# Guards folded into the ratios, scales by halves, other orders on all engines, and 22 constant products on TensorE

## The chip, the cores and the metric

The kernel runs on one core of one Trainium2 chip. The metric is device time in microseconds (us) for one execution of the whole program. The core's engines run side by side and meet only at semaphores: TensorE (PE in the profile, its weight loads PEld), VectorE (DVE), ScalarE (ACT), GpSimd (POOL), and SyncE (SP), which here only issues DMAs.

## The reference

Two layers over `x` of 4 batches by 256 tokens by 256 features, cut to what matters:

```python
def _smooth_quant_linear(x, w):
    amax_x = jnp.max(jnp.abs(x), axis=0)
    amax_w = jnp.max(jnp.abs(w), axis=0)
    s = jnp.sqrt(jnp.maximum(amax_x, EPS) / jnp.maximum(amax_w, EPS))
    s = jnp.maximum(s, EPS)
    xs, ws = x / s, w * s
    x_scale = jnp.maximum(jnp.max(jnp.abs(xs), axis=-1, keepdims=True), EPS) / QMAX
    w_scale = jnp.maximum(jnp.max(jnp.abs(ws), axis=-1, keepdims=True), EPS) / QMAX
    x_q = jnp.clip(jnp.round(xs / x_scale), -QMAX, QMAX)
    w_q = jnp.clip(jnp.round(ws / w_scale), -QMAX, QMAX)
    return x_q @ w_q.T * x_scale * w_scale.T
...
x = x + tanh(g_xattn) * (silu(gate) * up through two such linears, per batch)   # gate, up: one linear of 2*128 outputs
x = x + tanh(g_ffn) * moe(layernorm(x))
# moe: top-1 gate over E = 8 experts, capacity 128 of 1024 tokens each;
#      expert e: gelu(rows @ w1[e]) @ w2[e], w1 256x1024, w2 1024x256, float32
```

`EPS` is 1e-6 and `QMAX` 127. Inputs are float32; each expert's `w1` and `w2` are 1 MB each.

## The kernel before

It is written engine by engine. Each engine's program is a list of calls of small helpers (`turn_w(0)`, `scale1(1, 0)`, and so on, the first argument the batch or the expert), written out by hand, and every helper begins with its semaphore waits. An engine takes its list strictly in order, so a wait that isn't over holds all that stands behind it. Nothing else sets the order.

**The front** handles the four batches `b`, each with one pair of PSUM banks `bk[b]`. VectorE makes the layer norm's statistics (`bn`, `aggr`, `var`), GpSimd the root by a power (`rstd1`, `shift1`), ScalarE the normed rows (`norm1`; batch 3 is GpSimd's). TensorE turns weights and rows (`turn_w`, `turn_x`). VectorE takes column maxima (`amax_w`, `amax_x`, `amax1` for both in one), guards them against EPS (`guard1`), and makes the ratio (`recip_w`, `ratio1`); GpSimd guards the ratio (`root1`, line 338) and raises it to the powers -0.5 and 0.5 (line 339, tile `sc`). ScalarE scales both operands (`scale1(b, a)`, a = 0 for x, 1 for w; line 495), TensorE turns them back (`turn2`, line 1149), VectorE takes row maxima (`amax2`), guard and reciprocal of both operands in one (`guard2`, `recip2`), ScalarE scales to integers (`quantise1`, line 504), GpSimd takes off the rounding constant (`round1`), TensorE turns again (`turn3`) and multiplies (`product1`). Between them lie `rows1` and `move_row1` (a row of x's scales, spread over the partitions), `gate_up` (line 752), `silu`, `act_product`. The down linear runs alike: `damax`, `dguard`, `drecip`, `amax3`, `ratio2`, `root2` (line 368), `scale2` (526, 527), `turn4` (1211), `amax4`, `guard4`, `recip4`, `quantise2` (534), `round2` (383, 385), `turn5` (1219 to 1224), `move2` (541, 542), `product2` (1231).

**The gate** adds into `x1` (`add_x`, 806), makes the logits (`logit_rows`, 815), the one-hot choice (`lmax_`, `ge`, `prio_`, `pmax_`, `onehot_`), places in each expert by small products (`positions`, 1243 and 1248), one-hot rows of slots (`hot0_`, `hotc_`), sorts the rows of expert 0 with one-hot products (`sort`, 1257), and finds for all experts the token numbers (`index`, 1267) and the norm's scales (`scales`, 1279), which wait for GpSimd's second norm (`mean2`, `rstd2`, after ScalarE's `square2`). From the index come `gidx` (1031) and the indirect DMAs that gather the rows of experts 1 to 7 from HBM (`gr`, 458).

**The experts** (`e` = 0 to 7): VectorE norms the rows (`expert_in`, 1049; for expert 0 line 1036), TensorE turns them (`slots_turn`, 1297), ScalarE or VectorE copies them (`turned`, 1042), TensorE makes the hidden rows in two halves m (`hidden(e, m)`, 1311, 16 records each), ScalarE applies gelu (620) and copies the rounded part (`hidden_high`, 627), VectorE the remainder (`hidden_low`, 1066). `w2` is split in two parts in the same way (`split_high` 560 on ScalarE, `split_low` 1058 on VectorE). `expert_out(e)` (1323, 1325) multiplies; `expert_add` and an indirect DMA (467) add into the output. The gates' softmax (lines 1085 to 1090) and `slot_gates` (1287) stand between.

`fill(b, a, n)` on TensorE runs n products of a constant 128x128 by constant 128x512 into bank a of `bk[b]`; nothing reads their result. Before, it is called once, `fill(3, 0, 6)`, at TensorE's very start (line 1118).

## Time and profile before

| what | us |
|---|---|
| median of 3 runs | 126.55 |
| lowest and highest of them | 125.59, 126.75 |
| the profiled execution's own time | 123.9 |
| its span, first to last instruction | 122.2 |
| busy TensorE, VectorE, ScalarE, GpSimd | 101.8, 82.1, 73.2, 57.5 |
| mean granted clock of TensorE | 0.944 |

The profiled execution is one run; 1.7 us of its 123.9 lie outside the span. Busy time of different engines overlaps, so it does not add up. The granted clock is a share of full speed, 1.00 being 2.4 GHz and 0.50 1.2 GHz.

### The profile page before, as it was taken

The page shows a single profiled execution, that of the slowest core. Times are in us where ns is not written, and L with a number is a line of the kernel's source. Part 1 is how long each engine was busy: PE and PEld are TensorE (multiplying, and loading weights), DVE is VectorE, ACT ScalarE, POOL GpSimd, SP SyncE. Part 2 cuts the span into 40 slices and gives each one's busy share as a digit, 9 for nine tenths or more (in the row PEclk, how much of TensorE's full clock was granted, in tenths as well). Part 3 has the DMA queues.
Part 4 walks back from the last instruction along what each step waited for, and adds up shares of the span by engine and source line. Part 5 has one row for each costly group of instructions (what it writes and reads, how often), then busy time and mean ns, then how long its engine had stood idle before and what let it go on. Part 6 is the DMA issues. An engine that isn't in the chain of part 4 may idle for free.

```text
span 122.2 us, 2208 instructions
## 1 busy us (share of the span) xinstructions
PE 101.8 (83%) x734; PEld 89.2 (73%) x734; DVE 82.1 (67%) x231; ACT 73.2 (60%) x159; POOL 57.5 (47%) x124
## 2 busy tenths in 40 slices
PE   1866199798765599996899899999999999999930
PEld 0244199696643488885799899999898989999810
DVE  1688488879877647955259964859494957667430
ACT  4045588998977872696535535848493948667000
POOL 6357845974997975580778400404040402203042
PEclk9999967999999968998559999999999999999999
DMA  3996899997370202220169799999995010101011
GB/s 120 282 322 159 352 365 361 386 333 252 92 254 0 91 0 86 86 86 3 46 131 386 223 374 418 367 411 356 347 331 181 5 36 0 43 0 48 0 43 43
DMA packets 14090, 22.66 MB, mean 185 GB/s; under 512 B 1287, under 2 KB 11527, under 8 KB 13056
## 3 DMA queue, kind: packets, MB, share of 16 engines
q1 hardware_dynamic: 13312, 20.46, 47.9%
q0 software_dynamic: 768, 2.07, 5.1%
q8 instruction: 6, 0.10, 0.3%
q14 instruction: 4, 0.03, 0.1%
HBM read 20.46 MB, written 2.10 MB: 185 GB/s over the span
## 4 chain that ended last, share of the span: by engine, by line
PE 52%; POOL 11%; DVE 11%; DMA 8%; SPq 5%; ACT 5%; issue 4%; POOLq 1%; DVEq 0%; ACTq 0%
PE bk L1311 19%; PE bk L1323 12%; PE bk L1325 6%; DMA gates<-in_g_ffn 5%; DMA gr<-out,gidx 3%; PE bk L1149 3%; PE bk L1231 3%; SPq L236 2%; DVE w2p L1058 2%; POOL sc L368 2%; POOL wide_a L362 2%; POOL rsd L398 2%; SPq L224 1%; SPq L221 1%; PE bk L1287 1%
## 5 line engine op out<-in xcount | busy, mean ns | idle before, releaser
L467 POOL DMA_INDIRECT out<-xrow,sidx x8 | 10.9, 1357 | 40.2 <-DVE xrow L1078 40.2
L1311 PE MATMUL bk<-rows_w,w_sb 128*128 128x128 f32 x192 | 25.2, 290 | 0.5 <-DVE rows_w L1042 0.5
L1311 PEld LDWEIGHTS bk<-rows_w,w_sb 128*128 128x128 f32 x192 | 24.3, 206 | 1.1 <-DVE rows_w L1042 0.9
L1323 PE MATMUL bk<-w2p,hh 128*128 128x512 f32 x64 | 23.4, 406 | 0.0
L1325 PE MATMUL bk<-w2p,hl 128*128 128x256 f32 x64 | 17.9, 280 | 0.0
L560 ACT ACTIVATE w2p<-w_sb 128x1024 fp32r<-128x1024 f32 x12 | 12.0, 1046 | 8.5 <-PE bk L1325 8.5
L620 ACT ACTIVATE bk<-bk 128x512 f32<-128x512 f32 x16 | 9.3, 581 | 8.7 <-PE bk L1311 8.7
L1058 DVE TENSOR_TENSOR w2p<-w_sb,w2p 128x1024 fp32r<-128x1024 f32 x12 | 14.1, 1219 | 0.3
L1066 DVE TENSOR_TENSOR hl<-bk,hh 128x512 fp32r<-128x512 f32 x16 | 10.9, 687 | 5.0 <-ACT hh L627 5.0
L1323 PEld LDWEIGHTS bk<-w2p,hh 128*128 128x128 f32 x64 | 12.0, 188 | 2.6
L1325 PEld LDWEIGHTS bk<-w2p,hl 128*128 128x128 f32 x64 | 12.1, 189 | 0.0
L458 POOL DMA_INDIRECT gr<-out,gidx x8 | 8.4, 1044 | 5.3 <-DVE gidx L1031 3.1
L1076 DVE SCALAR_TENSOR_TENSOR xrow<-bk,gt,gr 128x256 f32<-128x256 f32 x8 | 3.9, 484 | 9.6 <-PE bk L1325 7.0
L627 ACT ACTIVATE hh<-bk 128x512 fp32r<-128x512 f32 x16 | 9.5, 593 | 0.3
L1149 PE MATMUL bk<-ident,wide_a 128*128 128x128 f32 x32 | 5.4, 315 | 2.6 <-ACT wide_a L495 2.5
L504 ACT ACTIVATE wide_b<-bk,q1r 128x256 f32<-128x256 f32 x16 | 6.5, 482 | 1.3 <-DVE q1r L746 1.3
L734 DVE TENSOR_REDUCE am<-bk 128x2 f32<-128x512 f32 x8 | 5.4, 687 | 2.8 <-PE bk L1149 2.7
L486 ACT ACTIVATE rows_w<-x,sh,rs 128x256 f32<-128x256 f32 x6 | 3.3, 592 | 6.0 <-POOL sh L325 6.0
L1149 PEld LDWEIGHTS bk<-ident,wide_a 128*128 128x128 f32 x32 | 4.3, 163 | 3.1 <-ACT wide_a L495 3.0
L495 ACT ACTIVATE wide_a<-bk,sc 128x256 f32<-128x256 f32 x16 | 6.4, 493 | 0.0
L1231 PE MATMUL bk<-wT,intsT 128*128 128x265 f32 x16 | 5.9, 506 | 0.0
L355 POOL TENSOR_SCALAR ints<-wide_b 128x512 bf16<-128x512 f32 x8 | 4.9, 617 | 1.3 <-ACT wide_b L504 1.2
(166 smaller groups left out, 227.1 us busy)
## 6 DMA issues: line engine op xcount, KB each, us to landing
w_sb<-in_w SPq DMA_DIRECT2D x12, 1024.0 KB, 5.9
x<-in_x SPq DMA_DIRECT2D x4, 256.0 KB, 4.1
cw<-in_ctx_gu SPq DMA_DIRECT2D x4, 256.0 KB, 5.4
cw<-in_w SPq DMA_DIRECT2D x1, 1024.0 KB, 5.5
out<-x SPq DMA_DIRECT2D x4, 256.0 KB, 2.1
x<-in_w SPq DMA_DIRECT2D x1, 1024.0 KB, 4.8
wide_a<-in_w SPq DMA_DIRECT2D x1, 1024.0 KB, 5.3
wide_b<-in_w SPq DMA_DIRECT2D x1, 1024.0 KB, 8.1
```

Of the source, the lines that this page charges most:

```text
L458: nc.gpsimd.indirect_dma_start(gr[:, e], None, out_rows, bass.IndirectOffsetOnAxis(ap=gidx[:, e:e + 1], axis=0), bounds_check=B * T - 1, o ...
L467: nc.gpsimd.indirect_dma_start(out_rows, bass.IndirectOffsetOnAxis(ap=sidx[:, e:e + 1], axis=0), yo[:, e % 2, :], None, bounds_check=B * T ...
L560: nc.scalar.activation(w2p[:, e % 2, n:n + NF // 2, 0], w2v[:, n:n + NF // 2], ACT.Copy).then_inc(w2high_ready, 1)
L620: nc.scalar.activation(HB[e % 2][:, m, :], HB[e % 2][:, m, :], ACT.Gelu_apprx_tanh).then_inc(gelu_ready, 1)
L627: nc.scalar.activation(hh[:, e % 2, 4 * m:4 * m + 4].rearrange("p n c -> p (n c)"), HB[e % 2][:, m, :], ACT.Copy).then_inc(hhigh_ready, 1)
L1058: last = nc.vector.tensor_tensor(w2p[:, e % 2, part, 1], w2v[:, part], w2p[:, e % 2, part, 0].bitcast(F32), ALU.subtract)
L1066: nc.vector.tensor_tensor(hl[:, e % 2, part].rearrange("p n c -> p (n c)"), HB[e % 2][:, m, :], hh[:, e % 2, part].bitcast(F32).rearrange( ...
L1149: ins = nc.tensor.transpose(bk[b][:, a, j * D + k * P:j * D + (k + 1) * P], xs1[:, b, a * K + k, j * P:(j + 1) * P], ident[:])
L1231: ins = nc.tensor.matmul(bk[b][:, j, 0:D + G], aT2[:, b, j * P:(j + 1) * P], wT2[:, b], start=True, stop=True)
L1311: ins = nc.tensor.matmul(HB[e % 2][:, m, n * C:(n + 1) * C], wv[:, k, f:f + P], xgT[:, e % B, k], start=(k == 0), stop=(k == K - 1))
L1323: nc.tensor.matmul(YB[e % 2], hh[:, e % 2, n], w2p[:, e % 2, n].rearrange("p a d -> p (a d)"), start=(n == 0), stop=False)
L1325: ins = nc.tensor.matmul(YB[e % 2][:, 0:D], hl[:, e % 2, n], w2p[:, e % 2, n, 0], start=False, stop=(n == NF - 1))
```

## The change

- **Guards.** `amax1` is gone: w's and x's maxima are taken apart in all batches. The guard goes over w alone; the guard of x's maximum and GpSimd's guard of the ratio (lines 338 and 367) become one operand: `floor_w` makes max(EPS / w, EPS²), and `ratio1` takes the larger of x / w and that floor, in two instructions, one for each column. `dfloor` does the same for the down linear.
- **Halves.** `guard2`, `recip2`, the wait of `quantise1`, `split_low`, `split_high` and `expert_out` go by halves, with a semaphore count for each.
- **The gate.** `ge` and `prio_` become one form of instruction, two for each batch. In `rows1` two float32 products become transposes.
- **Orders.** The lists of ScalarE, VectorE, GpSimd and TensorE are written anew; SyncE's list keeps its order.
- **Constant products.** 22 more, in ten calls of `fill`: 9 among the first batches' turns, 9 between `turn3(3)` and `turn4(3)`, 4 ahead of the first `hidden`.

Instructions in all: VectorE 233 to 256, GpSimd 128 to 120, ScalarE 153 both.

```diff
             def root1(b):
 
                 pool.wait_ge(ratio1_ready, b + 1)
-                link(nc.gpsimd.tensor_scalar(ra1[:, b], ra1[:, b], EPS * EPS, None, ALU.max))
...
             def quantise1(b, a):
 
-                act.wait_ge(recip1_ready, b + 1)
+                act.wait_ge(recip1_ready[a], b + 1)
...
-            def split_high(e):
+            def split_high(e, h):
 
                 act.wait_ge(w2_here[e % NW2], 16 * (e // NW2 + 1))
                 if e >= 2:
                     act.wait_ge(y_used, e - 1)
                 w2v = w2_place[e % NW2].rearrange("p (n d) -> p n d", n=NF)
-                for n in (0, NF // 2):
-                    nc.scalar.activation(w2p[:, e % 2, n:n + NF // 2, 0], w2v[:, n:n + NF // 2],
-                                         ACT.Copy).then_inc(w2high_ready, 1)
-
...
+                part = slice(h * NF // 2, (h + 1) * NF // 2)
+                nc.scalar.activation(w2p[:, e % 2, part, 0], w2v[:, part], ACT.Copy).then_inc(w2high_ready, 1)
...
+            def floor_w(b):
+
+                dve.wait_ge(dve_c, done["recip_w", b])
+                done["floor_w", b] = mark(nc.vector.tensor_scalar(fl1[:, b], rw1[:, b], EPS, EPS * EPS, ALU.mult, ALU.max))
+
             def ratio1(b):
 
-                dve.wait_ge(dve_c, done["recip_w", b])
-                nc.vector.tensor_tensor(ra1[:, b], am1[:, b, 0:K], rw1[:, b], ALU.mult).then_inc(ratio1_ready, 1)
+                dve.wait_ge(dve_c, max(done["floor_w", b], done["amax_x", b]))
+                for k in range(K):
+                    ins = nc.vector.tensor_scalar(ra1[:, b, k:k + 1], am1[:, b, k:k + 1], rw1[:, b, k:k + 1],
+                                                  fl1[:, b, k:k + 1], ALU.mult, ALU.max)
+                ins.then_inc(ratio1_ready, 1)
...
+            def recip2(b, a):
+
+                dve.wait_ge(dve_c, done["guard2", b, a])
+                part = slice(a * J, (a + 1) * J)
+                nc.vector.reciprocal(q1r[:, b, part], q1s[:, b, part]).then_inc(recip1_ready[a], 1)
...
             def ratio2(b):
 
-                dve.wait_ge(dve_c, max(done["amax3", b], done["drecip", b]))
-                nc.vector.tensor_scalar(ra2[:, b:b + 1], ama[:, b:b + 1], EPS, rwd[:, b:b + 1], ALU.max,
-                                        ALU.mult).then_inc(ratio2_ready, 1)
+                dve.wait_ge(dve_c, max(done["amax3", b], done["dfloor", b]))
+                nc.vector.tensor_scalar(ra2[:, b:b + 1], ama[:, b:b + 1], rwd[:, b:b + 1], fld[:, b:b + 1], ALU.mult,
+                                        ALU.max).then_inc(ratio2_ready, 1)
...
-                for j in range(J):
-                    nc.tensor.matmul(bk[b][:, 1, j * P:(j + 1) * P], q1s[:, b, j:j + 1].to_broadcast([P, P]),
-                                     ident[:], start=True, stop=True)
+                pe.wait_ge(recip1_ready[0], b + 1)
+                for j in range(J):
+                    nc.tensor.transpose(bk[b][:, 1, j * P:(j + 1) * P], q1s[:, b, j:j + 1].to_broadcast([P, P]),
+                                        ident[:])
...
-            def expert_out(e):
-
-                pe.wait_ge(w2low_ready, e + 1)
-                if e >= 2:
+            def expert_out(e, m):
+
+                pe.wait_ge(w2low_ready, 2 * e + m + 1)
+                pe.wait_ge(hlow_ready, 2 * e + m + 1)
+                if e >= 2 and m == 0:
                     pe.wait_ge(y_ready, e - 1)
...
+            fill(1, 1, 4)
+            turn4(2)
             turn5(0)
-            turn4(2)
+            fill(2, 1, 3)
             product2(0)
+            turn5(1)
+            fill(2, 1, 1)
             turn4(3)
...
+            fill(2, 0, 2)
             slots_turn(0)
+            fill(2, 0, 2)
             hidden(0, 0)
+            hidden(0, 1)
             slots_turn(1)
-            hidden(0, 1)
-            for e in range(1, E):
+            expert_out(0, 0)
+            hidden(1, 0)
```

ScalarE, before, after its table load: `norm1` (486), then the gates' tanh (480), then the first scalings (495).

```order
L486 ACTIVATE rows_w<-x,sh,rs 128x256 x6
L480 ACTIVATE tg<-gates 128x2
L495 ACTIVATE wide_a<-bk,sc 128x256 x8
L504 ACTIVATE wide_b<-bk,q1r 128x256 x4
L495 ACTIVATE wide_a<-bk,sc 128x256 x4
```

And after the change, in the same place.

```order
L486 ACTIVATE rows_w<-x,sh,rs 128x256 x6
L495 ACTIVATE wide_a<-bk,sc 128x256 x10
L504 ACTIVATE wide_b<-bk,q1r 128x256 x2
L495 ACTIVATE wide_a<-bk,sc 128x256 x2
L504 ACTIVATE wide_b<-bk,q1r 128x256 x4
```

The tanh stands no longer ahead of the scalings; it comes further down the list, between `quantise1(3, 0)` and `silu(2)`, still ahead of gelu's table load.

TensorE at the end of the gate, before: from the places of batch 3 (1243, 1248) by scales (`carried`), index (`tokens`) and the last sort (`x1,wide_b`) to the first hidden product (1311).

```order
L1243 MATMUL bk3<-onehot,ones 128x16 x6
...
L1267 MATMUL bk0<-tokens,dw 128x8 x2
L1279 MATMUL bk1<-carried,dw 128x16 x2
L1257 MATMUL bk0<-x1,wide_b 128x256 x2
L1279 MATMUL bk1<-carried,dw 128x16 x2
L1267 MATMUL bk0<-tokens,dw 128x8 x4
L1297 MATMUL bk3<-ident,rows_w 128x128 x2
L1311 MATMUL bk0<-rows_w,w1_sb 128x128 x8
```

After the change (1318 are the places, 1354 scales, 1342 index, 1332 the sort, 1192 constant products).

```order
L1318 MATMUL bk3<-onehot,ones 128x16 x6
...
L1354 MATMUL bk1<-carried,dw 128x16 x2
L1342 MATMUL bk0<-tokens,dw 128x8 x4
L1354 MATMUL bk1<-carried,dw 128x16 x2
L1342 MATMUL bk0<-tokens,dw 128x8 x2
L1354 MATMUL bk1<-carried,dw 128x16 x2
L1332 MATMUL bk0<-x1,wide_b 128x256 x2
L1192 MATMUL bk2<-identb,upper 128x512 x2
L1372 MATMUL bk3<-ident,rows_w 128x128 x2
L1192 MATMUL bk2<-identb,upper 128x512 x2
L1386 MATMUL bk0<-rows_w,w1_sb 128x128 x16
```

The last sort now comes last, behind six pairs of small products, and both hidden halves of expert 0 follow without the turn of expert 1 between them.

VectorE at the experts' start, before: the copy of expert 0's turned rows (1042), expert 1's rows (1049), w2's remainder (1058), the softmax (1085 to 1090), the hidden remainder (1066).

```order
L1042 COPY rows_w<-bk 128x256
L1049 TENSOR_SCALAR rows_w<-gr,rsx 128x256
L1058 TENSOR_TENSOR w2p<-w_sb,w2p 128x4x256 x2
L1085 TENSOR_SCALAR below<-half 128x64
...
L1090 TENSOR_TENSOR chosen<-onehot,zs 128x64
L1066 TENSOR_TENSOR hl<-bk,hh 128x512
L1049 TENSOR_SCALAR rows_w<-gr,rsx 128x256
L1066 TENSOR_TENSOR hl<-bk,hh 128x512
```

After the change (950, 982, 974, 989 and 955 in the same roles).

```order
L950 COPY rows_w<-bk3 128x256
L982 TENSOR_TENSOR w2p<-w2_sb,w2p 128x4x256 x2
L974 TENSOR_SCALAR rows_w<-gr,rsx 128x256
L989 TENSOR_TENSOR hl<-bk0,hh 128x512 x2
L974 TENSOR_SCALAR rows_w<-gr,rsx 128x256
L955 TENSOR_SCALAR below<-half 128x64
```

w2's remainder now stands ahead of the gathered rows, and the softmax behind both hidden remainders of expert 0.

## Rows read from the trace of the kernel before

**Rows 1.** The page, busy engines, and granted clock in 40 slices.

```profile
PE 101.8 (83%) x734; PEld 89.2 (73%) x734; DVE 82.1 (67%) x231; ACT 73.2 (60%) x159; POOL 57.5 (47%) x124
...
PEclk9999967999999968998559999999999999999999
```

**Rows 2.** Windows: length, busy by engine, granted clock, DMA share, GB/s.

```profile
15.30:36.70 21.40, 18.67 (x158) 16.33 (x157) 17.47 (x55) 18.97 (x52) 15.47 (x34) 0.92 0.83 291
16.30:19.70 3.40, 3.40 (x18) 3.22 (x16) 2.75 (x9) 2.97 (x9) 2.18 (x5) 0.50 1.10 388
43.60:47.00 3.40, 3.40 (x11) 2.79 (x10) 1.39 (x6) 1.58 (x6) 2.99 (x12) 0.50 0.00 0
52.70:57.20 4.50, 4.10 (x37) 3.46 (x37) 2.07 (x12) 3.48 (x6) 2.12 (x7) 1.00 0.14 51
57.20:64.00 6.80, 5.45 (x23) 4.88 (x24) 2.97 (x9) 3.45 (x7) 4.48 (x5) 0.50 0.34 80
67.80:117.00 49.20, 49.16 (x364) 45.97 (x364) 34.10 (x49) 28.88 (x46) 10.84 (x8) 1.00 0.54 192
```

**Rows 3.** Timeline 10 to 14 us: start, duration, engine, line, idle before.

```profile
10.69 1.03 POOL L339 TENSOR_TENSOR sc<-ra,powers 128x4 f32<-128x4 f32 x1
13.73 0.20 ACT L480 ACTIVATE tg<-gates 128x2 f32<-128x2 f32 x1 [2.21 <-DMA gates<-in_g_ffn]
13.84 0.46 ACT L495 ACTIVATE wide_a<-bk,sc 128x256 f32<-128x256 f32 x1
```

**Rows 4.** Groups by line and form: busy and mean ns of one.

```profile
L1118 PE MATMUL bk<-identb,upper 128*128 128x512 bf16 x6 | 2.7, 630 | 2.6 <-POOL upper L298 2.6
...
L614 ACT ACT_TABLE_LOAD x1 | 1.3, 1283 | 0.0
...
L718 DVE RECIPROCAL rw<-am 128x2 f32<-128x2 f32 x4 | 0.6, 157 | 0.1
```

**Rows 5.** Timeline 38.9 to 50.3 us: batch 3's way to its last product.

```profile
38.98 0.51 ACT L526 ACTIVATE wide_b<-wide_a,sc 128x256 f32<-128x256 f32 x1 [0.78 <-POOL sc L368]
...
44.09 0.40 POOL L385 TENSOR_SCALAR ints<-wide_b 128x256 bf16<-128x256 f32 x1
...
45.71 1.76 PE L1231 MATMUL bk<-wT,intsT 128*128 128x265 f32 x4
...
47.31 0.38 PE L1219 MATMUL bk<-ident,ints 128*128 128x128 f32 x2
...
49.07 1.14 PE L1231 MATMUL bk<-wT,intsT 128*128 128x265 f32 x4
```

**Rows 6.** Timeline 50 to 60 us: gate's end to the first hidden product.

```profile
50.26 1.11 PE L1257 MATMUL bk<-x,wide_b 128*128 128x256 f32 x4
...
52.88 0.29 PE L1243 MATMUL bk<-onehot,ones 128*128 128x16 bf16 x6
...
56.08 1.04 PE L1267 MATMUL bk<-tokens,dw 128*128 128x8 f32 x8
...
57.44 0.54 DVE L1036 TENSOR_SCALAR rows_w<-bk,rsx 128x256 f32<-128x256 f32 x1
...
58.30 1.33 POOL L458 DMA_INDIRECT gr<-out,gidx  x1 [3.15 <-DVE gidx L1031]
58.77 0.42 DVE L1042 COPY rows_w<-bk 128x256 f32<-128x256 f32 x1 [0.52 <-PE bk L1297]
```

**Rows 7.** Timeline 62 to 69 us: the experts' start.

```profile
62.44 0.43 DVE L1049 TENSOR_SCALAR rows_w<-gr,rsx 128x256 f32<-128x256 f32 x1 [3.24 <-DMA gr<-out,gidx]
...
62.79 2.35 DVE L1058 TENSOR_TENSOR w2p<-w_sb,w2p 128x1024 fp32r<-128x1024 f32 x2
...
66.76 0.69 DVE L1066 TENSOR_TENSOR hl<-bk,hh 128x512 fp32r<-128x512 f32 x1
```

**Rows 8.** The chain that ended last: start us, us, what.

```profile
68.32 1.79 PE bk L1311 x16
...
76.51 0.23 PE bk L1297 x2
```

More of the change, by code:

```diff
@@ L105, in gated_smoothquant_moe_kernel @@
         rwd = sb("rwd", [P, B])
+        fld = sb("fld", [P, B])
         ama = sb("ama", [P, B])
@@ L406, in _ @@
             shift1(1)
-            more_consts()
             rstd1(2)
@@ new lines, in _ @@
+            prio_(2)
+            prio_(1)
+            pmax_(2)
+            pmax_(1)
+            onehot_(1)
+            ovr(0)
+            add_x(2)
+            onehot_(2)
+            token(1)
+            loc_(1)
+            hot0_(1)
+            logit_rows(3)
+            hot0_(2)
+            lmax_(3)
+            add_x(3)
+            prio_(3)
+            ovr(1)
+            pmax_(3)
+            loc_(2)
+            onehot_(3)
+            hotc_(1)
+            hotc_(2)
+            loc_(3)
```

654 lines of the change are left out of this document (348 added, 306 removed).

## The prediction

> **What bounds the kernel now.** I read the page first: TensorE is busy for 101.8 of 122.2 us, and the line of granted clock shows that the program falls into parts [rows 1]. Then I cut the span into windows [rows 2]. From 67.8 to 117.0 TensorE is busy for 49.16 of 49.20 us at full clock: this part is its own work and nothing else. After it come 5.2 us of last addition and last scattered write, which the change doesn't touch. Before 67.8 it is otherwise. Between 15.3 and 36.7 ScalarE is busy 18.97 and VectorE 17.47 of 21.4 us, so they and their hand-overs set the pace there; and three stretches have the clock at half, 16.3 to 19.7, 43.6 to 47.0 and 57.2 to 64.0. The timeline then shows what ends which wait: ScalarE stands idle for 2.21 us until the gates' scalars land at 13.7 [rows 3], batch 3 waits for TensorE before its last product [rows 5], and at the experts' start TensorE works at half clock and then waits for rows [rows 6, 7].
>
> So three things have to be costed: (A) when batch 3's last `product2` ends, now 49.07 + 1.14 = 50.2; (B) from there to the first hidden product, now at 59.25, right behind the copy that ends at 59.2 [rows 6], thus 9.05 us; (C) from there to TensorE's end at 117.0 [rows 2], now 57.75 us.
>
> **A, the front.** The tanh leaves its place ahead of the first scalings. GpSimd's power for batch 0 is done at 10.69 + 1.03 = 11.72, the scaling starts at 13.84 [rows 3]; the tanh's wait was the last to end, and what is late next is the power. So batch 0 starts 2.1 us earlier. In its new place the tanh is cheap (0.20) and its data long there.
>
> Rule against row: in the trace that tanh takes 0.20 us with no table load beside it; the load of 1283 ns stands before gelu [rows 3, 4]. The Trainium skill, ScalarE: Activation LUTs, "What ACT_TABLE_LOAD costs", prices each switch to another set at 1283 ns plus a drain of about 1380. If tanh and silu lay in different sets, the new place between two silus would cost two switches, by the page about 5.3 us, and the forecast would be a loss of over 1 us. Here the trace speaks for one set, and I put nothing in the sum.
>
> Then VectorE's list: 23 more instructions (3 from maxima taken apart, 8 floors, 4 more ratios, 8 guards and reciprocals by halves). The nearest row is a 128x2 reciprocal at 157 ns [rows 4]: 23 x 0.157 = 3.6 us, nearly all in the front. VectorE idles 21.40 - 17.47 = 3.9 us in 15.3 to 36.7 [rows 2], so the additions would fill its gaps if they fell into them. GpSimd loses 8 small ones. What the halves give is that a quantisation no longer waits for the other operand's maximum. My walk through the new lists, with each instruction at its duration in this trace, finds the early 2.1 us mostly eaten by 36: batch 3's rows are normed by GpSimd behind more work, its first ratio comes no sooner than now, and ScalarE, with gaps closed, has `quantise2(2)` ahead of `scale2(3)`. `scale2(3)` starts at about 39, as now (38.98). So this part gives 0; it could give the full 2.1 or cost what VectorE adds.
>
> The gain of A comes after it. Now `round2(3)` ends at 44.09 + 0.40 = 44.5, but `turn5(3)` starts only at 47.31, because `product2(2)` stands ahead at half clock, 45.71 to 47.5 [rows 5]. In the new order batch 2 is ready some 1.5 us sooner. Of the 9 products ahead of this place each costs 0.22 (half the 0.43 of the first six, which ran back to back in 2.7 us [rows 4]) to 0.43; they lie where TensorE waits for `scale2` and `round2`, 9 x 0.22 = 2 us in waits of 10.6 - 6.9 = 3.7 us that the timeline has from 33.0 to 43.6. I take the clock to stay full here. Then `turn5(3)` follows at about 44.7, takes 0.8, and what is late next is ScalarE: both `square2(0)` and `square2(1)`, 1 us each, now stand ahead of `move2(3)`, which so starts at about 45.5 and takes 0.76. `product2(3)` runs from 46.4 to 47.6: **A = 2.6 us earlier**. Bounds: 0 (the front comes later by as much) and 4.7 (the early 2.1 is kept).
>
> **B, the gate's end.** From the end of `product2(3)` to the end of batch 3's places pass now 3.0 us (52.88 + 0.29, less 50.2) [rows 6], and in the new list about as many instructions stand there. Behind the places TensorE has six pairs of small products, each about 0.52 (two pairs take 1.04), then the last sort, 1.11 [rows 6]: 3.1 + 1.1. Then the normed rows 0.1 + 0.54, the turn 0.4, the copy 0.42 + 0.1 [rows 6]. Sum at full clock 3.0 + 3.1 + 1.1 + 0.65 + 0.4 + 0.55 = 8.8. Two constant products twice lie in waits of 0.6 and 0.5 us for these steps and cost nothing unless they come at half clock (2 x 0.43 = 0.86, 0.3 too much). Index now stands ahead of the last sort, so the gather is issued about 1.6 us before the sort's end.
>
> The clock: it fell at 57.2 after a stretch from 52.7 that TensorE was busy for 4.10 of 4.50 us, but with products of 8 and 16 columns and one sort among them [rows 2, 6]. The new order has 3 us of nothing but such products, and no constant one among them. I expect it to fall again, a little ahead of the last sort. A stretch at half clock lasted 3.4 us twice and 6.8 once [rows 2]; I take the middle, 5.1. Half of it is lost, less 0.25 in waits: 2.3 us, of which 1.2 before the first hidden product. **B = 8.8 + 1.2 = 10.0, 0.95 later.**
>
> **C, the experts.** Work at full clock: from the hidden half at 68.3 to 117.0, 48.7; before it three halves of 1.79 and two turns of 0.23 [rows 8], 5.8. Together 54.5, with a hand-over 54.6, against 57.75 now; the 3.1 between them are clock (half of the 4.75 us from 59.25 to 64.0, 2.4) and waits. Does a wait remain? The gather lands 62.44 - 58.30 = 4.1 us after its issue [rows 6, 7]; from `gidx` to `expert_in(1)` is 5.3 us. In the new list `gidx` is ready 1.6 us before the sort's end, the first hidden product starts 1.5 behind it and runs 3.6: rows are needed 6.7 us after `gidx`, and there at 5.3, unless VectorE is late: its `split_low` (2.35) now stands ahead of the rows, begins 0.1 behind the copy and ends 2.5 us into the 3.6. `expert_out(0, 0)` needs the hidden remainder: first half done at +1.8, gelu and copy about 0.6 each, remainder 0.69 [rows 7], so +3.7, and TensorE is there at +3.8. The softmax (1.8 us) no longer stands ahead of it. From then on each expert has the same order as now. So no wait over 0.1; the other half of the clock's loss, 1.1, remains: **C = 55.7, 2.05 earlier.**
>
> **Sum:** 2.6 - 0.95 + 2.05 = 3.7 us. The span becomes 118.5, the profiled execution 123.9 - 3.7 = 120.2. The median of the runs is 2.65 above that execution; the difference goes onto it: 126.55 - 3.7, **122.9 us**.
>
> **Rivals.**
>
> No fall of the clock: the constant products ahead of the first hidden one, and the sort before them, hold it. For it: two full-size pairs within 2 us; against it: they come behind the empty stretch. Then the 2.3 us are not lost: 120.6.
>
> The early start is kept: batch 0's 2.1 us pass through the front. For it speaks that ScalarE, the busiest engine there at 18.97 of 21.4 us, starts that much earlier; against it, that batch 3 hangs on GpSimd and VectorE. 122.9 - 2.1 = 120.8.
>
> The front gives nothing: ScalarE's squares, the additions on VectorE or a fall of the clock at 43 as now take A back to 0. 122.9 + 2.6 = 125.5, within 1% of now.
>
> Slower: VectorE becomes the front's bound. Its small instructions each wait for the one before (guard, reciprocal, floor, ratio), so the 3.6 us come onto the path instead of into its gaps, and as each batch's ratio is late, so are GpSimd's power and all behind it. If besides the 9 constant products before `turn4(3)` find no wait, 2 us more: A = 2.6 - 3.6 - 2.0 - its 2.1 that the trace may keep elsewhere, thus -5.1 at the worst, 130.6, and -2.4, 127.9, if half of it holds. It decides from the point where the front loses over 2.4 us against now, as B and C give 1.1. That the idle 3.9 us are as large as the additions speaks against it.
>
> **How the numbers follow.** Chances: forecast 0.45 (121.5 to 124.5), no fall 0.20, early start kept 0.12, front gives nothing 0.16, slower 0.07. A measurement of this kernel can tell about 1% from no change, so faster is below 125.3: 0.45 + 0.20 + 0.12 and a little of the fourth, 0.80; same 0.13; slower 0.07. The range of 119.0 to 126.0 reaches over the two faster rivals with their own 1.6 us of play and over the fourth, and leaves out the slower one and both faster ones together.
>
> **What would show it.** First scaling at about 11.7 instead of 13.84; `scale2(3)` near 39; full clock from 40 to 50; `turn5(3)` within 0.5 us of `round2(3)`; `product2(3)` ending near 47.6; half clock around the last sort; first hidden product at 57.6; no gap over 0.3 us in TensorE from there on; its end at 113.3. Wrong would be: `scale2(3)` away from 39 by over 1.5 us, the clock full across the gate's end, or TensorE waiting for rows of experts 1 to 3.

## Result and profile after

The changed kernel takes 117.59 us (median of 10 executions, 115.07 to 120.34), the kernel before took 127.21 beside it (125.47 to 129.00): a ratio of 0.916, 95% interval 0.908 to 0.923. It is faster by 8.4%, and the forecast of 122.9 (119.0 to 126.0) lies 5.3 us too high, outside its own range. Ratios here are formed from the executions near each kernel's shortest, so they can differ a little from the ratio of the medians.

The profiled execution took 115.12 us (span 113.4), one of the short ones; before it was 123.9 (122.2). The same lines of the page as in [rows 1]:

```profile
PE 100.6 (89%) x748; PEld 85.6 (75%) x748; DVE 85.1 (75%) x254; ACT 72.8 (64%) x159; POOL 55.8 (49%) x116
...
PEclk9999999999999999999999999999999999999995
```

TensorE's busy time is 1.2 us less although 22 products came in: the three stretches at half clock of [rows 2], 13.6 us together, are gone, and the granted clock reads 1.00 until TensorE's end. (It reads 1.00 from the start on in both profiles, and yet the first products run at half speed in both: in the changed kernel three constant products take 1.49 us at 6.45 and 0.81 us at 10.95.) The chain that ended last is shared out so:

```profile
PE 63%; DVE 21%; ACT 4%; DMA 3%; issue 2%; POOL 2%; POOLq 1%; SPq 1%; DVEq 0%
```

The windows that answer to [rows 2] (length, busy by engine, granted clock, DMA share, GB/s):

```profile
15.30:33.00 17.70, 15.37 (x136) 12.10 (x135) 17.21 (x61) 16.53 (x46) 14.28 (x30) 1.00 0.83 285
...
44.90:53.20 8.30, 7.87 (x64) 6.33 (x60) 6.08 (x31) 3.76 (x11) 5.76 (x16) 1.00 0.18 67
53.20:57.40 4.20, 4.09 (x35) 3.93 (x35) 3.33 (x4) 1.26 (x3) 3.29 (x4) 1.00 0.41 126
57.40:108.30 50.90, 50.79 (x380) 47.70 (x380) 36.15 (x57) 32.15 (x51) 13.27 (x11) 1.00 0.58 212
```

In the front VectorE is now busy for 17.21 of 17.70 us: it has become the busiest engine there. And yet the front is shorter. The timeline, at the places of [rows 3], [rows 5] and [rows 6]:

```profile
10.44 1.01 POOL L340 TENSOR_TENSOR sc<-ra,powers 128x4 f32<-128x4 f32 x1 [1.16 <-DVE ra L741]
...
11.48 3.98 ACT L495 ACTIVATE wide_a<-bk,sc 128x256 f32<-128x256 f32 x10 [1.08 <-POOL sc L340]
...
28.42 0.23 ACT L480 ACTIVATE tg<-gates 128x2 f32<-128x2 f32 x1
...
36.13 0.51 ACT L526 ACTIVATE wide_b<-wide_a,sc 128x256 f32<-128x256 f32 x1
...
41.35 0.66 POOL L385 TENSOR_SCALAR ints<-wide_b 128x256 bf16<-128x256 f32 x1
...
42.07 0.44 PE L1294 MATMUL bk<-ident,ints 128*128 128x128 f32 x2 [0.60 <-POOL ints L385]
...
43.74 1.16 PE L1306 MATMUL bk<-wT,intsT 128*128 128x265 f32 x4 [0.21 <-ACT wT L542]
...
50.30 1.11 PE L1332 MATMUL bk<-x,wide_b 128*128 128x256 f32 x4
...
53.21 3.84 PE L1386 MATMUL bk<-rows_w,w_sb 128*128 128x128 f32 x32 [0.15 <-DVE rows_w L950]
...
57.38 0.47 PE L1397 MATMUL bk<-w2p,hh 128*128 128x512 f32 x1
```

Batch 0's scaling starts at 11.48 instead of 13.84, as the power is what ends the wait now. `scale2(3)` starts at 36.13 instead of 38.98, the last `product2(3)` ends at 44.90 instead of 50.2, the first hidden product starts at 53.21 instead of 59.25, TensorE ends at 108.2 instead of 117.0. In the three parts of the prediction: A 5.3 us earlier, B 8.3 instead of 9.05, C 55.0 instead of 57.75. Together 8.8, the difference of the two profiled executions.

### The profile page after: what moved, and what is told of

It is laid out like the page before. It is cut to its first block, busy times and chain, and to the rows that moved or that the text cites. A ratio compares the mean times of both kernels' runs of the same rounds, so it can differ in the third digit from the quotient of the medians.

```text
span 113.4 us, 2268 instructions
## 1 busy us (share of the span) xinstructions
PE 100.6 (89%) x748; PEld 85.6 (75%) x748; DVE 85.1 (75%) x254; ACT 72.8 (64%) x159; POOL 55.8 (49%) x116
## 4 chain that ended last, share of the span: by engine, by line
PE 63%; DVE 21%; ACT 4%; DMA 3%; issue 2%; POOL 2%; POOLq 1%; SPq 1%; DVEq 0%
PE bk L1386 25%; PE bk L1397 13%; PE bk L1399 7%; DVE am L754 4%; DMA cw<-in_ctx_gu 3%; PE bk L1332 3%; DVE am L717 2%; PE bk L1306 2%; PE bk L1372 2%; DVE wide_a L775 2%; PE bk L1354 2%; DVE am L710 2%; PE bk L1362 1%; DVE ra L741 1%; DVE q1s L762 1%
## 5 line engine op out<-in xcount | busy, mean ns | idle before, releaser
L467 POOL DMA_INDIRECT out<-xrow,sidx x8 | 10.9, 1360 | 38.4 <-DVE xrow L1001 38.4
L1386 PE MATMUL bk<-rows_w,w_sb 128*128 128x128 f32 x192 | 23.2, 275 | 0.2 <-DVE rows_w L950 0.2
L1386 PEld LDWEIGHTS bk<-rows_w,w_sb 128*128 128x128 f32 x192 | 22.3, 192 | 0.9 <-DVE rows_w L950 0.6
L1192 PE MATMUL bk<-identb,upper 128*128 128x512 bf16 x28 | 9.8, 460 | 2.6 <-POOL upper L300 2.6
L1192 PEld LDWEIGHTS bk<-identb,upper 128*128 128x128 bf16 x28 | 3.0, 112 | 4.7 <-POOL upper L300 2.6
L340 POOL TENSOR_TENSOR sc<-ra,powers 128x4 f32<-128x4 f32 x4 | 4.0, 1011 | 3.5 <-DVE ra L741 3.5
L1223 PEld LDWEIGHTS bk<-ident,wide_a 128*128 128x128 f32 x32 | 3.5, 144 | 2.7 <-ACT wide_a L495 2.7
```

The costliest lines, as they stand in the source:

```text
L467: nc.gpsimd.indirect_dma_start(out_rows, bass.IndirectOffsetOnAxis(ap=sidx[:, e:e + 1], axis=0), yo[:, e % 2, :], None, bounds_check=B * T ...
L1192: nc.tensor.matmul(bk[b][:, a, :], upper[:], identb[:].unsqueeze(1).to_broadcast([P, 4, P]), start=True, stop=True)
L1223: ins = nc.tensor.transpose(bk[b][:, a, j * D + k * P:j * D + (k + 1) * P], xs1[:, b, a * K + k, j * P:(j + 1) * P], ident[:])
L1386: ins = nc.tensor.matmul(HB[e % 2][:, m, n * C:(n + 1) * C], wv[:, k, f:f + P], xgT[:, e % B, k], start=(k == 0), stop=(k == K - 1))
```

## Experiments

There are 18 runs; 13, 14 and 17 are the two kernels themselves again, and 18 is run 12 again. Their profiles are compared by the same marks: the first scaling, `scale2(3)`, the end of `product2(3)`, the first hidden product, TensorE's end. "B" and "C" are the prediction's stretches.

The first scaling moves by itself from one execution to the next: it starts between 13.01 and 14.30 in the five profiles with the tanh ahead of it, between 10.99 and 12.44 in the fifteen with the tanh moved. So for the front the distance from the first scaling says more than the place in the span. In four profiles of the changed kernel's front (after, 14, 15, 17) it is 24.65 to 24.66 us to `scale2(3)` and 33.42 to the end of `product2(3)`.

**1. The changed kernel without its 22 constant products** (the six at the start stay).

> The changed kernel without its 22 constant products; orders, guards and halves stay. If the gain is mostly the clock that these products hold, half-clock stretches come back in the profile, and the time rises by 3 to 5 us above the changed kernel's 117.6 (a half-clock stretch of 3.4 us costs up to 1.7). If the gain is mostly the orders, it rises by 0 to 1.5 us, and scale2(3) still starts near 36.1, product2(3) ends near 45.

118.94 us (118.53 to 120.04), ratio 0.964 (0.954 to 0.973). The front keeps its time, `product2(3)` ends at 44.91 (33.62 behind the first scaling, 0.2 more), although the clock fell at its beginning; the loss is behind it, B 9.9 and C 57.1:

```profile
12.00:16.00 4.00, 3.82 (x20) 3.75 (x21) 3.74 (x17) 3.88 (x12) 3.76 (x9) 0.57 0.97 384
48.00:52.00 4.00, 4.00 (x25) 3.82 (x25) 1.81 (x10) 1.33 (x2) 2.22 (x6) 0.72 0.02 6
52.00:56.00 4.00, 2.71 (x9) 1.59 (x9) 2.48 (x6) 0.41 (x2) 3.08 (x4) 0.50 0.34 86
56.00:60.00 4.00, 4.00 (x21) 4.00 (x20) 1.52 (x3) 1.18 (x2) 3.09 (x4) 0.50 0.88 336
```

Between 12 and 16 TensorE is slowed and next to nothing is lost; from 49 to 60 the half-speed products are on the path. The profiled execution is 3.7 us longer than the changed kernel's (118.86 against 115.12), the median only 1.35 (118.94 against 117.59): by the first the 3 to 5 us expected of the clock came, by the second the 0 to 1.5 of the orders. That the medians lie so close fits with run 14, where the changed kernel's own clock falls too.

**2. The kernel before with the tanh moved, nothing else.**

```diff
             norm1(2)
-            tanh_gates()
             scale1(0, 0)
...
             quantise1(3, 0)
+            tanh_gates()
             move1(2)
```

> The kernel before with one edit: ScalarE's tanh of the gates stands behind quantise1(3, 0) instead of ahead of the first scaling. My prediction's walk says that the 2.1 us are eaten by the front: 0 to 0.5 us faster. If ScalarE's early start passes through, about 2 us faster, with scale2(3) at about 37 instead of 39.

124.22 us (121.76 to 126.2), ratio 0.991 (0.982 to 1.000). First scaling at 11.35, `scale2(3)` at 36.59: 2.4 us earlier than before, all of the early start, as the second alternative had it (25.24 us from the one to the other, 25.14 before). `product2(3)` ends only 1.1 us earlier, at 49.08; the clock is down at its turns, at half from about 39.4 to 46.3.

**3. The kernel before with the 22 constant products alone,** at the nearest places.

> The kernel before with 22 constant products put into its own order: 9 among the first turns, 9 around turn4 and turn5, 4 around the first slots_turn. If the clock carries the gain, full clock through most of the front and 3 to 5 us faster; if the orders carry it, 0 to 1.5 us. If constant products alone get in the way of an order that has no waits there, slower.

123.96 us (120.7 to 129.19), ratio 0.994 (0.984 to 1.005): not told apart from before. In the profile `product2(3)` ends at 47.85 behind a `scale2(3)` at 38.26: these 9.6 us took 11.2 before, at half clock in part. Here the clock is full from 13 to 48 and falls from 54.5 to 57.9, ahead of the first hidden product. Other executions took up to 129.2 us at a mean clock of 0.91; where they lost it, no profile shows.

**4. The changed kernel with the tanh put back ahead of the first scaling.**

> The changed kernel with the tanh back ahead of the first scaling. The gates' scalars land near 12.5 to 13.7 and the first scaling goes from 11.5 to there. If the early start passes through the new front, 1 to 2 us slower than the changed kernel and product2(3) ends at 46 to 47 instead of 44.9. If VectorE alone sets the front's pace, under 0.7 us slower.

120.15 us (117.82 to 120.55), ratio 0.955 (0.942 to 0.967). First scaling at 14.30, `scale2(3)` at 39.68, 3.6 later than in the changed kernel for a start 2.8 later; `product2(3)` at 49.42. The effect is larger than the 1 to 2 us expected. The start passes through whole; the other 0.7 arise in a front whose clock is at half from 13.2 to 20.0, and behind it the clock falls again from 47.3 to 50.7.

**5. 24 small VectorE instructions more.** A copy beside each guard, reciprocal and floor of the changed kernel, such as

```diff
                 nc.vector.reciprocal(q1r[:, b, part], q1s[:, b, part]).then_inc(recip1_ready[a], 1)
+                nc.vector.reciprocal(spare[:, b, (2 + a) * J:(3 + a) * J], q1s[:, b, part])
```

> The changed kernel with 24 further small VectorE instructions in the front, each a copy of one that stands beside it and written to places that nothing reads: the 8 guards and 8 reciprocals by halves (128x2) and the 4 + 4 floors, once more. The computation is unchanged. Theory 1, the price on record (0.157 us each, and VectorE now carries the chain from 10 to 31 us): the end of the last product2(3), 44.9 in the changed kernel, comes 24 x 0.157 = 3.8 us later, at 48.7, and the time is some 3 % longer. Theory 2, a small instruction that waits for nothing holds the engine for 0.06 to 0.09 us from issue to issue, and part of them fall in gaps: 0 to 24 x 0.075 = 1.8 us, product2(3) ends between 44.9 and 46.7. Both are read in the profile at equal clock; the number of VectorE's instructions there is 278 against 254.

118.29 us (117.22 to 118.48), ratio 0.938 (0.930 to 0.945). `scale2(3)` at 36.93 and `product2(3)` at 45.70, both 0.8 later; but the first scaling was 0.24 earlier here (11.24), and counted from it both are 1.04 later: 0.043 us for each of the 24, little more than a quarter of the price in the prediction. Theory 2. The kernel's own rows say why: the next instruction starts long before the one shown has run its 0.15 us.

```profile
7.88 0.14 DVE L724 TENSOR_SCALAR am<-am 128x2 f32<-128x2 f32 x1
7.99 0.17 DVE L704 TENSOR_SCALAR nm<-mv 128x2 f32<-128x2 f32 x1
8.07 0.16 DVE L705 TENSOR_SCALAR ve<-mv 128x2 f32<-128x2 f32 x1
8.14 0.15 DVE L730 RECIPROCAL rw<-am 128x2 f32<-128x2 f32 x1
```

Starts 0.07 to 0.11 apart, durations of 0.14 to 0.17 (changed kernel). One that needs the result of the one just before it takes its full length: the guard at 38.98 lasts 0.17, its reciprocal starts at 39.18. The copies of run 5 needed no such result, and no ratio was among them: the two instructions of `ratio1` start 0.18 apart (11.60 and 11.78), so the four more of these cost more than 0.043 each.

**6. The guards back on GpSimd** in the changed kernel.

```diff
                 pool.wait_ge(ratio1_ready, b + 1)
+                link(nc.gpsimd.tensor_scalar(ra1[:, b], ra1[:, b], EPS * EPS, None, ALU.max))
...
-                for k in range(K):
-                    ins = nc.vector.tensor_scalar(ra1[:, b, k:k + 1], am1[:, b, k:k + 1], rw1[:, b, k:k + 1],
-                                                  fl1[:, b, k:k + 1], ALU.mult, ALU.max)
+                nc.vector.scalar_tensor_tensor(out=ra1[:, b], in0=am1[:, b, 0:K], scalar=EPS, in1=rw1[:, b],
+                                               op0=ALU.max, op1=ALU.mult).then_inc(ratio1_ready, 1)
```

> The changed kernel with the guard of the ratios back on GpSimd: the maximum with EPS*EPS stands again ahead of root1 and root2, the 8 floors are out, and ratio1 is one VectorE instruction over both halves instead of two. The computation is unchanged. 12 VectorE instructions fewer, 8 GpSimd ones more, the orders as in the changed kernel. Theory 1 (the guards' move is a trade of VectorE's time for GpSimd's latency, and the latency is what counts in the front): each power comes 0.3 to 0.5 us later at the four places that the chain passes, product2(3) ends 0.5 to 1.5 us later than 44.9. Theory 2 (VectorE is the chain from 10 to 31 us, so 12 instructions less help): 0.5 to 1 us earlier. Theory 3, the on-record walk: no difference above 0.3 us.

116.22 us (115.0 to 117.35), ratio 0.915 (0.905 to 0.924), like the changed kernel. `product2(3)` ends at 44.66, within 0.3: theory 3. Counted from the first scaling it ends 0.4 earlier (33.03 against 33.42, and 32.99 in runs 12 and 18 with the same guards). This part of the change gains nothing and, if anything, costs 0.4.

**7. The halves joined:** guard and reciprocal over both operands, where the second half's stood.

> The changed kernel with the guard and the reciprocal ahead of the first quantisation over both operands again (4 of each instead of 8): they stand where the second half's stood, and the first quantisation waits for both. The computation is unchanged; 8 VectorE instructions fewer. Theory 1 (what the halves give is that a quantisation need not wait for the other operand's maximum): the first quantise1, at 15.32 in the changed kernel, starts 1 us or more later, and product2(3) ends 0.5 to 1.5 us later than 44.9. Theory 2 (the early start and the clock are all that the front gained, halves are even): product2(3) ends within 0.3 us of 44.9. Theory 3 (8 instructions less on the bound engine): 0.3 to 0.6 us earlier.

122.53 us (121.05 to 124.54), ratio 0.965 (0.954 to 0.976). The largest effect of all, and none of the three theories had its size: `scale2(3)` at 41.67, `product2(3)` at 50.43, both 5.5 later. ScalarE's first quantisations in the changed kernel and, below it, with the halves joined (busy and mean ns; idle ahead of them and what ended it), 13 to 36 and 13 to 41 us:

```profile
L504 ACT ACTIVATE wide_b<-bk,q1r 128x256 f32<-128x256 f32 x16 | 6.7, 498 | 1.0 <-DVE q1r L769 1.0
```

```profile
L504 ACT ACTIVATE wide_b<-bk,q1r 128x256 f32<-128x256 f32 x16 | 6.7, 496 | 6.2 <-DVE q1r L768 6.2
```

ScalarE stands for 5.2 us more, waiting for reciprocals. Not all of this is the wait itself: the granted clock of 15.3 to 33 is 0.76 in this profile (half from 24.5 to 34.8), so TensorE's turns are late too. Counted from the first scaling, the last `scale1(3)` ends 1.5 us later than in the changed kernel and `scale2(3)` starts 5.7 later; 4.2 of these arise while the clock is down, and how much of the 4.2 is the clock isn't separated.

**8. The kernel before with the experts' stretch of the change alone.**

> The kernel before with only the experts' stretch of the change: expert_out, split_high and split_low by halves, hidden(0, 1) ahead of the second transposition, expert_out(0, 0) ahead of hidden(1, 0), slot gates later. No constant products, the front untouched. The computation is unchanged. In the two profiles this stretch (first hidden product to TensorE's end) took 57.7 us before and 55.0 after. Theory 1 (term C on record: waits of about 1 us go by the new order and 1.1 us by the clock): with the clock falling as before, the stretch takes 56.5 to 57.0, a ratio of 0.990 to 0.995. Theory 2 (it is the order alone): 55.0 to 55.5, a ratio near 0.98. Theory 3 (it is the clock alone, since TensorE's work is the same): 57.5 to 58, ratio 1.00.

123.52 us (120.6 to 125.19, 4 executions) beside 126.25; no interval could be formed for the ratio. C is 56.8 against 57.7: theory 1. `expert_out(0, 0)` starts 6.2 us behind the first hidden product instead of 12.4. The order alone is worth 0.9; run 1 has the order and the fall of the clock, and there C is 57.1. The rest of C's gain comes only with the clock held up; but the clock alone doesn't give it either, as run 10 shows.

**9. The changed kernel with the last four constant products only.**

> The changed kernel with only the last 4 of its 22 constant products (two ahead of and two behind slots_turn(0)); the other 18 are out. The computation is unchanged. Without all 22 the front kept its time in the profile (last product2(3) ended at 44.91 against 44.90), although the clock fell to 0.57 between 12 and 16; what was lost, lay behind it: 9.9 us instead of 8.3 to the first hidden product and 57.2 instead of 55.0 in the experts' stretch. Theory 1 (only the last four pay): product2(3) ends within 0.3 us of 44.9, 8.3 to 10 us to the first hidden product, 55.0 to 55.7 behind it, the time like that of the changed kernel within 1 %, a ratio of 0.91 to 0.925. Theory 2 (the earlier ones hold the clock up for what follows): the half-clock stretch begins near 49 as without all 22, the time is that of the kernel without any, a ratio near 0.96.

117.2 us (116.81 to 117.67), ratio 0.946 (0.939 to 0.953). Between the two theories: `product2(3)` at 44.86, but the clock falls at about 49.4, to 56.3 (B 10.2, C 55.5), with a mean of 0.964 in all four executions. The four save 1.7 us against none. They give the whole median of the changed kernel (117.59, and 117.07 in run 17); what the other 18 add are the executions of 115.1 us, which are balanced in the median by ones of 118 to 120.

**10. The kernel before with both cheap parts,** tanh and 22 constant products.

> The kernel before with the two cheap parts of the change together: the tanh behind quantise1(3, 0), and the 22 constant products at the places nearest to those of the changed kernel. No halves, no guards moved, no orders, the experts' stretch as before. The computation is unchanged. Alone they gave 1.1 us (tanh; 2.4 at scale2(3), half of it lost again while the clock was down at turn5(3)) and 3.2 us (constant products) in the profiles. Theory 1 (they add, and the clock held up gives the tanh's full 2.4): scale2(3) at 36.2, product2(3) ends near 45.5, TensorE at 111.3, a ratio of 0.955 to 0.965; orders, halves and experts are then worth the other 3 us. Theory 2 (not additive, TensorE's own work bounds the stretch behind scale2(3)): product2(3) ends near 47, ratio 0.975.

122.5 us (119.63 to 123.97), ratio 0.972 (0.958 to 0.987). The time is theory 2's, but by another way: the clock fell from 42.2 to 45.6 in spite of the products, `scale2(3)` at 37.37, `product2(3)` at 48.62.

From 45.6 on this profile has the clock at 1.00, with the experts in the old order, and C is 56.96. TensorE then waits twice for experts' rows:

```profile
60.36 0.51 PE L1297 MATMUL bk<-ident,rows_w 128*128 128x128 f32 x2 [0.85 <-DVE rows_w L1049]
...
65.26 0.50 PE L1297 MATMUL bk<-ident,rows_w 128*128 128x128 f32 x2 [0.82 <-DVE rows_w L1049]
```

So of C's 2.75 us the full clock alone gives 0.8 (57.7 to 57.0), the order alone 0.9 (run 8), and both together 2.75: the old order spends the faster clock on waits, which the new one hasn't.

**11. The kernel before with tanh moved and halves,** in the old orders.

> The kernel before with the tanh moved, and besides the guard and the reciprocal ahead of the first quantisation by halves, each directly behind its own maximum, in the old orders (8 VectorE instructions more, no constant products). The computation is unchanged. Joining the halves in the changed kernel moved scale2(3) from 36.1 to 41.7. Theory 1 (halves are worth much wherever they stand): scale2(3) 2 us or more ahead of the 36.6 that the moved tanh alone gave. Theory 2 (the new orders put one operand's quantisation ahead of the other's scaling and so need the halves; in the old orders nothing waits for them): scale2(3) within 0.7 us of 36.6. Theory 3 (the on-record price): 8 x 0.157 = 1.3 us later.

126.4 us (124.44 to 127.34), ratio 1.011 (0.997 to 1.024). `scale2(3)` at 40.84, 4.3 later than with the tanh alone, 1.1 of them a later first scaling. Theory 1 falls: in the old orders the halves gave nothing. Why it lost so much more than theories 2 and 3 allow isn't settled; its clock was down from 25.4 to 28.8 and from 35.6 to 39.0 (and behind `scale2(3)` from 45.8 to 49.3 and 59.5 to 69.7).

**12. Guards on GpSimd and 26 constant products.**

```diff
             sort(2)
+            fill(2, 0, 1)
             positions(3)
+            fill(2, 0, 1)
             scales(1)
             index(1)
+            fill(2, 0, 1)
             index(2)
+            fill(2, 0, 1)
```

> A version meant to beat both: the kernel with the guards back on GpSimd (116.2 us against 126.3 of before, equal to the changed kernel), with 4 further constant products of 512 columns between sort(2) and index(2), where TensorE runs some 100 products of 8 and 16 columns from 46.9 to 50.3 and after which the clock falls in part of the executions (there the last sort takes 2.05 us instead of 1.11, and the first hidden product comes 10.2 instead of 8.3 us after product2(3)). The computation is unchanged. Theory 1 (the clock falls for want of columns there): the four cost 4 x 0.23 = 0.9 us at most and the fall goes or comes later in more of the executions; the median is 115 to 116, its spread smaller. Theory 2 (the fall comes anyway): 0.5 to 0.9 us longer than the version it is made from, 117.

115.96 us (115.38 to 116.41), ratio 0.936 (0.930 to 0.942). B 8.9 and C 55.0 in the profile, the clock at 1.00 throughout. The narrow spread is the gain.

**13, 14. Both kernels profiled once more.**

> The kernel before itself, profiled once more. Its profiled execution took 123.9 us, its median in the runs beside the changed kernel 127.2, with a mean granted clock of 0.89 to 0.93 in most executions against 0.944 in that profile. Theory 1 (the 3 us are clock falls in the front, where TensorE's gaps are largest): further half-clock windows between 12 and 36, and product2(3) ends later than the 50.2 of the first profile, by most of the difference. Theory 2 (they lie around the last sort, where the changed kernel's longer executions lose theirs): the front as in the first profile, 10 us or more from product2(3) to the first hidden product.

124.33 us. The granted clock was down in four stretches: 8.8 to 12.2 and 32.7 to 36.1, where the first profile has none, 42.9 to 46.3, and 56.6 to 66.8, 10.2 us instead of the 6.8 in [rows 2]; the one at 16.3 is missing:

```profile
32.00:36.00 4.00, 3.81 (x21) 3.25 (x21) 2.79 (x9) 2.66 (x7) 3.64 (x10) 0.59 0.75 252
...
60.00:64.00 4.00, 3.36 (x17) 3.07 (x16) 2.18 (x3) 1.44 (x3) 3.39 (x3) 0.50 0.46 127
64.00:68.00 4.00, 4.00 (x25) 4.00 (x25) 3.27 (x10) 1.19 (x3) 3.09 (x4) 0.65 0.82 323
```

The first scaling started at 13.01, 0.8 earlier than in [rows 3], and `scale2(3)` at 37.81. `product2(3)` ended at 49.05, B 8.9, C 59.4. Neither theory: here it was C that lost.

> The changed kernel itself, profiled once more. Its first profile was one of its shortest executions (115.1 against a median of 117.6). In two relatives of it, with guards back on GpSimd and with the last four constant products only, the clock fell at 50.5 and gave 10.2 to 10.3 us from product2(3) to the first hidden product and 55.5 behind it. Theory 1 (the changed kernel's median execution is like that): product2(3) ends at 44.9, first hidden product near 55.1, TensorE ends at 110.6, 117.6 us. Theory 2 (its longer executions lose in the front): product2(3) 1 us or more later.

118.0 us. `scale2(3)` 36.59, `product2(3)` 45.35, B 10.33, C 55.40, TensorE's end 111.1. Theory 1. Its last sort and first hidden product, and windows around them:

```profile
51.57 2.05 PE L1332 MATMUL bk<-x,wide_b 128*128 128x256 f32 x4
...
55.68 4.24 PE L1386 MATMUL bk<-rows_w,w_sb 128*128 128x128 f32 x32
```

```profile
44.00:50.00 6.00, 5.81 (x51) 5.23 (x51) 5.38 (x28) 3.27 (x10) 5.02 (x19) 0.98 0.24 89
50.00:51.00 1.00, 1.00 (x7) 1.00 (x6) 0.27 (x3) 0.00 (x0) 0.10 (x1) 0.50 0.00 0
51.00:55.70 4.70, 4.70 (x15) 2.69 (x14) 1.94 (x9) 1.74 (x3) 3.05 (x3) 0.50 0.18 48
```

The sort takes 2.05 us instead of 1.11: this is the fall of the clock that the prediction put "a little ahead of the last sort"; it lasted from 49.8 to 56.6. The first profile hadn't it. This execution's mean clock was 0.964, and that of the executions around the median (117.55 and 117.59 us) 0.966, so they most likely have it too.

**15, 16. The four further products in the changed kernel; and eight products only** (these four and the last four).

> The changed kernel with 4 further constant products of 512 columns between sort(2) and index(2), the places that they had in the version with the guards on GpSimd (115.96 us, 115.38 to 116.41). The computation is unchanged. Theory 1 (they hold the clock up in the changed kernel as well): a median of 115.5 to 116.5, no execution above 117.5. Theory 2 (the version with the guards on GpSimd was steadier for another reason): a median of 117.5 to 118.5, the spread as before.

116.17 us (115.16 to 118.52), ratio 0.926 (0.916 to 0.936): the median of theory 1, but two of five executions still lay at a mean clock of 0.967 and 0.973, one of them above the 117.5 that the theory set as its bound.

> The version with guards on GpSimd and 26 constant products (115.96 us) without the 18 in the front: only the four between sort(2) and index(2) and the four around slots_turn(0) are left. The computation is unchanged. With the last four alone (guards on VectorE) all four executions lay at 116.8 to 117.7 with the clock falling near 50.5. Theory 1 (what counts is the columns just ahead of the last sort): 115.5 to 116.3, and no half-clock window behind 45. Theory 2 (the products in the front count too, since they were the difference between executions that always and executions that sometimes lose the clock): 117 to 118, with the clock falling near 50.5 in each.

117.15 us (115.72 to 117.67), ratio 0.927 (0.917 to 0.936): theory 2's time, and its profile has the clock down from 35.0 to 38.4 and from 52.0 to 55.4; two of the five executions took 115.7 and 116.0 all the same. Beside run 12 (115.96) this speaks for the products in the front as part of what makes the clock hold; run 9, without them, had the changed kernel's median all the same.

**17, 18. The changed kernel and the version of run 12 beside each other,** on one chip.

> The changed kernel itself, on the same chip as the version with 26 constant products, so that the two can be set beside each other. Theory 1 (the clock falls near 51 in more than half of its executions): a median of 117 to 118 and a spread of 115 to 119. Theory 2 (the longer executions of its first runs belonged to that chip): a median near 115.5.

> The version with the guards on GpSimd and 26 constant products, on the same chip as the changed kernel. Theory 1 (four products of 512 columns ahead of index(2) hold the clock through the last sort in most executions): a median 1 us or more below that of the changed kernel, most executions at a mean clock of 0.985 or more. Theory 2 (the two differ by chance): medians within 0.5 us.

The changed kernel: 117.07 us median (115.12, 115.20, 115.47, 118.67, 119.04, 120.13), ratio 0.932 (0.923 to 0.940). The other: 115.59 us (115.17 to 115.97 in six), ratio 0.934 (0.929 to 0.939). So it is no faster in a good execution, and 1.5 us better in the median, since none of its twelve executions in both runs is above 116.5. It is the version to keep. But the fall of the clock is not gone from it. Run 18's own profile has it:

```profile
51.00:54.50 3.50, 3.50 (x13) 1.67 (x12) 1.83 (x5) 1.41 (x2) 2.69 (x3) 0.54 0.12 37
```

It runs from 50.8 to 54.2, with B 9.64 and C 55.05, and costs 0.8 us in B against run 12's profile, which has none (B 8.88). In run 6, the same guards without the four products, it ran from 49.2 to 56.0 (B 10.28, C 55.48). So the four products make the fall later and shorter; that they make it rarer is not shown (a mean clock of 0.986 or more in 7 of these 12 executions, in 8 of the changed kernel's 20). And since neither the guards alone (run 6: two of four executions above 117) nor the four products alone (run 15: one of five above 118) were as steady, it stays open which of the two is behind the narrow spread.

## Why the prediction missed

**A: this is where the step failed.** Right were the first scaling (11.7 said, 11.48 came), that batch 3 would be scaled no sooner (the last `scale1(3)` ended at 25.00 before and 25.11 after), that `turn5(3)` would follow `round2(3)` at once (42.01, 42.07), and the way from `scale2(3)` to the end of `product2(3)`: 8.6 us said, 8.77 measured. Wrong was one sentence: "`scale2(3)` starts at about 39, as now". It starts at 36.1 to 36.6 in three profiles of the changed kernel, 2.4 to 2.9 earlier. The walk ended its care at the last scaling, and what lies behind it shrank: from the end of that scaling to `scale2(3)` 14.0 us before, 11.0 after. Of the 2.85 us at `scale2(3)` (38.98 to 36.13) 2.36 are the first scaling's own earlier start, and 0.5 is all that orders, halves and guards add. The early start passes through in the old orders and in the new: from the first scaling to `scale2(3)` it is 25.1 us before, 25.2 in run 2, 25.4 in run 4 and 24.7 after. A part of the wrong sentence was the price of the 23 small instructions, 0.157 us each and 3.6 in all; run 5 measures 0.043 for such as it copied, for 23 about 1 us, the four ratios somewhat more. Run 7 shows that the new orders need the halves, by up to 5.7 us, its slower clock included; that is no gain over before, as run 11 shows. Behind `scale2(3)` another 3.7 us come (`product2(3)` ends 12.5 us behind it in run 2, 8.8 after), where run 1 shows that not the constant products but the closer order keeps the clock up: without them it reads 1.00 from 36 to 45 and `product2(3)` ends at 44.91. So A is 5.3 us in the first profile and 4.9 in the second (run 14), beyond even the bound of 4.7 that the prediction set for it.

The mechanism that came true was that of the rival "the early start is kept", with a chance of 0.12. Its time did not: 120.8 is still 3.2 us too high. What spoke for it stands in [rows 2]: ScalarE, with 18.97 of 21.40 us the busiest engine of the stretch, started 2.1 us earlier.

**B:** 10.0 said; 10.33 in the second profile, 8.31 in the first and in run 17. The mechanism and about its size (2.3 us said for the clock in B and C together, 2.4 measured between the two profiles) were right for the executions with the fall, of which the median most likely is one; the rival "no fall of the clock" is the other kind. The chances of 0.45 and 0.20 should have been one case with both outcomes in it.

**C:** 55.7 said; 55.4 and 55.0. TensorE has no gap over 0.25 us from the first hidden product on, and 0.1 ahead of `expert_out(0, 0)`, as said. Runs 8 and 10 show what the sum of clock and waits couldn't: each alone is worth under 1 us, since the one is lost without the other.

**The step onto the median was the second miss, of the same size as the first.** The sum was made against the profiled execution and came to 120.2; 2.65 were added because before's median lay that much higher. But the losses that make before's executions longer need not exist in the changed kernel: run 13 has falls from 32.7 to 36.1 and up to 66.8, where none of the changed kernel's three profiles has one. (Run 13 was itself 1.9 us below the median of the kernel before on its chip, so it shows only part of what the median execution loses; the rest stays open.) Set right for A alone, the sum gives 120.2 - 2.7 = 117.5, and the changed kernel's execution with the fall took 118.0, its median 117.6. So 2.7 us of the 5.3 are A, 2.6 are the carried difference.

**Slower by VectorE's bound:** VectorE did become the busiest engine of the front (17.21 of 17.70 us; 21% of the chain over the whole program, 11% before). It cost about 1 us (run 5's price) instead of 3.6, since its instructions are cheap back to back, and the orders made up for it.

**The tanh and the tables.** Its new place shows 0.23 us and no load beside it; the trace of after has two loads, one ahead of silu and one ahead of gelu:

```profile
0.79 1.28 ACT L475 ACT_TABLE_LOAD   x1 [0.79 <-PEq L1511]
...
50.86 1.28 ACT L569 ACT_TABLE_LOAD   x1
```

The Trainium skill, ScalarE: Activation LUTs, "What ACT_TABLE_LOAD costs", prices a switch at 1283 ns and a drain; the trace agrees on the 1.28, and there was no switch to pay.

## To carry to other kernels

A duration in the profile is a latency. For a string of small instructions on VectorE take the distance between their starts where they are independent (0.07 to 0.11 us here, 0.18 for the ratios), and the full duration only in a chain.

Measure a front from its first event that moves, not from the span's start: 33.42 us came back in four profiles to 0.01 us, while the mark itself moved by 0.9.

Where a walk through lists gives "no change" for a start that comes 2 us earlier on the busiest engine, look for the reason to doubt the walk, not the start. Follow it to the end of the stretch.

When a kernel's executions differ by clock falls, profile it at least twice before the sum is set onto its median, and ask of each fall whether the changed kernel still has the place where it happens.

## What was not expected of the hardware

Half clock in the front from 12.3 to 15.7 us cost 0.2 us (run 1), the fall from 49.8 to 56.6 at the last sort 2.4 (run 14 against the first profile: 2.0 in B, 0.4 in C). One kernel on one chip gave 115.1 to 120.1 us within six executions, at mean clocks from 0.988 to 0.930. In run 6 the record shows TensorE busy for 5.00 of 5.00 us from 44.0 to 49.0, and the clock fell at 49.2 all the same; four constant products more in this stretch went with a fall that came later and was shorter (50.8 to 54.2 in run 18) or didn't come (run 12). And a fall's cost depends on the order around it: at the experts' start the full clock saved 0.8 us in the old order and 1.9 in the new one (C 57.7 and 57.0 in the first profile of before and run 10; 56.8 and 55.0 in run 8 and the changed kernel).
